# Second attention: routing in the last group's slots, and batch 1's last key block weighed in 16-bit halves

**Profile.** How to read it: one execution, slowest core, us unless ns; L and a number is a source line. 1 busy time by engine, 2 the same in 40 slices (tenths; PEclk the granted TensorE clock), 3 DMA queues, 4 the chain that set the end, 5 groups by cost and what they waited for, 6 DMA issues and landing times.

```text
span 376.3 us, 8203 instructions; the slowest of 8 cores (373.7 to 376.3 us)
## 1 busy us (share of the span) xinstructions
PE 353.5 (94%) x2802; PEld 201.3 (53%) x2802; DVE 262.2 (70%) x722; ACT 273.6 (73%) x626; POOL 207.0 (55%) x316
## 2 busy tenths in 40 slices
PE   6989999999999999998977998999999999999995
PEld 6456666656667666665544432223334236666663
DVE  3779665766665767666597988889998316666666
ACT  3679989989897999998645674666775765565562
POOL 6588888887899585688370536230000005656551
PEclk9989999999999999999999999999999999999999
DMA  6544653544344443234000003211111000001001
GB/s 137 206 117 115 163 137 84 143 115 130 87 108 107 97 101 84 56 80 93 1 1 2 0 16 38 48 29 16 29 17 28 17 0 2 1 2 30 3 0 30
DMA packets 26186, 23.20 MB, mean 62 GB/s; under 512 B 13728, under 2 KB 20128, under 8 KB 26144
## 3 DMA queue, kind: packets, MB, share of 16 engines
q1 hardware_dynamic: 25712, 22.27, 24.6%
q10 hardware_dynamic: 432, 0.39, 0.6%
HBM read 7.71 MB, written 0.52 MB: 22 GB/s over the span
## 4 chain that ended last, share of the span: by engine, by line
PE 67%; DVE 14%; ACT 9%; DMA 4%; issue 3%; POOL 2%; ACTq 0%; DVEq 0%
PE psum L1161 11%; PE psum L897 8%; PE psum L885 8%; PE psum L1701 7%; DVE at_neg_max L1902 6%; PE psum L1671 6%; PE psum L1172 6%; PE psum L866 5%; PE psum L1688 4%; PE psum L832 4%; ACT at_prob L976 4%; ACT at_probT L987 4%; PE psum L846 3%; DMA at_qmT<-packed_max 3%; DVE psum L1060 2%
## 5 line engine op out<-in xcount | busy, mean ns | idle before, releaser
L1902 DVE TENSOR_REDUCE at_neg_max<-psum 128x1 f32<-128x512 f32 x128 | 83.0, 684 | 13.3 <-PE psum L1671 13.0
L1855 ACT ACTIVATE at_probT<-psum 128x1024 f32<-128x1024 f32 x64 | 63.0, 1022 | 30.9 <-PE psum L1688 30.7
L1060 DVE CUSTOM_DVE_ANT_0 psum<-psum,causal 128x512 f32<-128x512 f32 (+3 forms) x128 | 58.9, 522 | 31.1 <-PE psum L866 31.1
L1074 POOL TENSOR_SCALAR at_prob<-at_prob,at_inv_total 128x128 f32<-128x128 f32 (+1 forms) x124 | 63.6, 531 | 29.6 <-DVE at_inv_total L1067 29.6
L976 ACT ACTIVATE at_prob<-psum,at_neg_max 128x512 f32<-128x512 f32 (+3 forms) x128 | 66.8, 545 | 10.4 <-DVE at_neg_max L1060 10.4
L1229 POOL TENSOR_TENSOR hidden_lo<-product,hidden_hi 128x512 f16<-128x512 f32 x33 | 37.6, 1157 | 38.2 <-ACT hidden_hi L1218 37.8
L1671 PE MATMUL psum<-keys,qT 128*128 128x512 f16 x128 | 45.3, 383 | 5.5 <-DVE at_neg_max L1902 4.1
L987 ACT ACTIVATE at_probT<-psum 128x512 f32<-128x512 f32 (+3 forms) x128 | 45.7, 451 | 1.2 <-PE psum L885 0.7
L885 PE MATMUL psum<-ident,at_prob 128*128 128x128 f32 x320 | 42.2, 280 | 0.9 <-POOL at_prob L1074 0.9
L866 PE MATMUL psum<-at_key,at_query 128*128 128x128 f16 (+7 forms) x256 | 40.9, 299 | 0.3 <-ACT at_prob L976 0.2
L1688 PE MATMUL psum<-at_qmT,keys 128*128 128x512 f16 x128 | 37.8, 380 | 2.3 <-DMA at_qmT<-packed_max 1.8
(11 more groups left out here) (240 smaller groups left out, 772.3 us busy)
## 6 DMA issues: line engine op xcount, KB each, us to landing
at_key<-at_halves SPq DMA_DIRECT2D x60, 128.0 KB, 2.4
at_query<-at_halves SPq DMA_DIRECT2D x60, 64.0 KB, 2.0
loaded_moe<-in_moe SPq DMA_DIRECT2D x4, 512.0 KB, 4.3
loaded_moe_down<-in_moe_down SPq DMA_DIRECT2D x2, 512.0 KB, 4.7
keys<-in_keys SPq DMA_DIRECT2D x4, 256.0 KB, 4.0
loaded_qk<-in_qk SPq DMA_DIRECT2D x3, 256.0 KB, 7.2
loaded_v<-in_v SPq DMA_DIRECT2D x1, 512.0 KB, 4.9
loaded_w<-in_w SPq DMA_DIRECT2D x1, 512.0 KB, 7.0
```

Of the source, the lines that this page charges most:

```text
L1060: op = dve.tensor_tensor_reduce(out=self.place[i], in0=self.place[i], in1=mask, scale=-1.0, scalar=-MASKED, op0=ALU.add, op1=ALU.min, accu ...
L1074: op = eng.tensor_scalar(prob, prob, self.inv_total[j][:, i:i + 1], 1.0, ALU.mult, ALU.mult)
L1855: act.activation(self.probT[group % 2][:, s, 2 * half:2 * half + 2, :].rearrange("p k t -> p (k t)"), self.s_bank[half], ACT.Exp, scale=RO ...
L1902: dve.tensor_reduce(self.neg_max[group % 2][:, t, s:s + 1], self.max_bank[n % 2], AX_X, ALU.max, negate=True).then_inc(self.max_done, 1)
```

**Timings so far.**

| what | value |
| --- | --- |
| time, median of 3 | 377.35 us (377.17 to 377.62) |
| profiled execution | 378.23 us; its span 376.3 us (slowest core; cores 373.7 to 376.3) |
| granted TensorE clock | 0.995 to 1.0 of full speed on all cores |
| busy, whole span | TensorE 353.5 us (94%), VectorE 262.2 (70%), ScalarE 273.6 (73%), GpSimd 207.0 (55%) |
| 270 to 280 us (groups 5 and 6) | TensorE 9.66 of 10 us, VectorE 9.43, ScalarE 7.01, GpSimd 0.45 |
| GpSimd, 128x512, float32 to a 16-bit half | rounded half 0.62 us, rest by subtraction 1.16 us |

**Reference program.**

```python
x = L0_attn_x                                   # 16 batches x 512 x 128, two batches per core
xn = layernorm(x)
x = x + causal_attention(xn) + gated_ffn(xn)    # layer 0
xn = layernorm(x)
x = x + attention1(xn) + experts(xn)            # layer 1

def attention1(x):                              # 16 heads of width 8
    q, v = x @ Wq.T, x @ Wv.T                   # heads split
    q = q * cos + rotate_half(q) * sin
    k_pos = cos + rotate_half(ones) * sin       # keys are a table
    attn = softmax(q @ k_pos.T * Dh ** -0.5)
    return (attn @ v) @ Wo.T + bo

def experts(x):                                 # 8 experts, top 2 per token
    multiplier, selected = sparsemixer(x @ router_w.T)   # two masked softmaxes
    dense_w = scatter(multiplier, selected)
    for e in range(8):
        h = silu(x @ w_gate[e].T) * (x @ w_up[e].T)
        out = out + dense_w[:, e:e + 1] * (h @ w_down[e].T)
```

**Modification.**

- Routing's 28 VectorE instructions (27 steps) move from behind the maxima of groups 5 and 6 to the ends of slots (7, 1), (7, 2) and (7, 3); ScalarE's two exponentials for it move behind the exponentials of (7, 1) and (7, 2).
- The transfers of batch 1's queries wait until group 2's second pair has landed.
- In groups 4 to 7 the last of four key blocks is weighed in 16-bit: GpSimd splits the probabilities of that block (each slot) and the values (once) into a rounded half and a rest; two passes then weigh [value half | value rest | ones] with both halves of the probabilities, so that `take_sums` adds the two value parts by one more reduction. GpSimd's packing stands between the splits. The column of ones moves from 8 to 16 in every strip.
- The experts' hidden halves share memory with the parts of even groups.

```diff
--- before.py
+++ after.py
@@ -158,7 +158,8 @@
             c.attention0 = Attention0(nc, c, ctx, layer0)
             c.beside = Beside(nc, c, ctx)
         c.attention1 = Attention1(nc, c, ctx)
-        c.hidden.append([[sb(f"hidden1_{k}_{n}", [P, SEQ], F16) for n in ("hi", "lo")] for k in range(NFH)])
+        first = c.attention1.parts[0]
+        c.hidden.append([[first[:, k, n, :] for n in range(2)] for k in range(NFH)])
         program(nc, c)
 
 
@@ -1545,8 +1546,12 @@
 
     PACK_HEADS = (4, 8, 12, 18)
     LAST = GROUPS - 1
+    ONES = 2 * DH
+    PARTS_FROM, PARTS_KEY = 4, NB - 1
     MOVED_FROM, QUERIES_BEFORE = 2, 3
-    ROUTING = (4, 0)
+    ROUTING = {(GROUPS - 1, 1): range(0, 9), (GROUPS - 1, 2): range(9, 19),
+               (GROUPS - 1, 3): range(19, Routing.STEPS)}
+    GATES = ((GROUPS - 1, 1), (GROUPS - 1, 2))
     WARM = ((0, 2), (0, 3))
 
     def __init__(self, nc, c, ctx):
@@ -1566,6 +1571,12 @@
         self.inv_total = sb("inv_total", [P, NB, GH])
         self.mixed = sb("mixed", [P, NB, H, DH])
         self.mixedT = sb("mixedT", [P, SEQ])
+        self.both = sb("both", [P, NB, GH, DH])
+        self.parts = [ctx.enter_context(nc.sbuf_tensor(f"at1_parts{n}", [P, GH, 2, SEQ], F16)) for n in range(2)]
+        self.val_parts = ctx.enter_context(nc.sbuf_tensor("at1_val_parts", [P, NB, H, STRIP], F16))
+        self.parts_hi, self.parts_made, self.val_hi, self.val_parts_made = map(
+            sem, ("parts_hi", "parts_made", "val_hi", "val_parts_made"))
+        self.summed = sem("summed")
 
         self.spare, self.y_bank = c.banks(0), c.banks(1)
         self.s_bank = [c.banks(2, 2), c.banks(4, 2)]
@@ -1582,10 +1593,7 @@
             sem, ("strips_copied", "values_ready", "inverted", "bias_added"))
 
 
-        self.routing_from = self.due(*self.ROUTING).stop
         steps = [(g, s) for g in range(GROUPS) for s in range(GH)]
-        self.routing_exp = [next(slot for slot in steps if n < self.due(*slot).stop)
-                            for n in (self.routing_from + 5, self.routing_from + Routing.PER_CHOICE + 5)]
         self.order = []
         for b in range(BATCH):
             for g, s in steps[:NG * GH]:
@@ -1697,9 +1705,17 @@
             pe.wait_ge(self.exp_done, 2 * GH * (group + 1))
 
             wait(pe, self.y_copied, group)
-        for s in range(GH):
-            mm = pe.matmul(self.y_bank[s * STRIP:(s + 1) * STRIP, :], self.val[:, key, g * GH + s, :],
-                           self.probT[group % 2][:, s, key, :], start=key == 0, stop=key == NB - 1)
+        if group >= self.PARTS_FROM and key == self.PARTS_KEY:
+            pe.wait_ge(self.val_parts_made, 1)
+            pe.wait_ge(self.parts_made, GH * (group - self.PARTS_FROM + 1))
+            for n in range(2):
+                for s in range(GH):
+                    mm = pe.matmul(self.y_bank[s * STRIP:(s + 1) * STRIP, :], self.val_parts[:, key, g * GH + s, :],
+                                   self.parts[group % 2][:, s, n, :], start=False, stop=n == 1)
+        else:
+            for s in range(GH):
+                mm = pe.matmul(self.y_bank[s * STRIP:(s + 1) * STRIP, :], self.val[:, key, g * GH + s, :],
+                               self.probT[group % 2][:, s, key, :], start=key == 0, stop=key == NB - 1)
         if key == NB - 1:
             mm.then_inc(self.y_ready, 1)
 
@@ -1881,8 +1897,8 @@
                         self.take(act, b, use, self.mixedT[:, :], self.spare)
                 self.exponentials(act, group, s, 0)
                 self.exponentials(act, group, s, 1)
-                if (group, s) in self.routing_exp:
-                    self.routing.scalar(act, self.routing_exp.index((group, s)))
+                if (group, s) in self.GATES:
+                    self.routing.scalar(act, self.GATES.index((group, s)))
                 if (g, s) == (0, GH - 1):
 
                     wait(act, self.y_ready, group)
@@ -1937,6 +1953,8 @@
     def move_maxima(self, sp):
         for group in range(self.MOVED_FROM, GROUPS):
             if group == self.QUERIES_BEFORE:
+
+                sp.wait_ge(self.maxima_turned, 16 * (self.moved_pair(group - 1, 1) + 1))
                 self.move_queries(sp, 1)
             for pair in range(2):
 
@@ -1955,11 +1973,20 @@
         g = group % NG
         dve.wait_ge(self.spare_filled, self.nth(at, f"sums {g}"))
         src = self.spare.rearrange("p (t h s) -> p t h s", t=NB, h=GH)
-        dve.reciprocal(self.inv_total[:, :, :], src[:, :, :, DH]).then_inc(self.inverted, 1)
-        dve.wait_ge(self.inverted, group + 1)
         inv = self.inv_total[:, :, :].rearrange("p t (h a) -> p t h a", a=1).broadcast_to([P, NB, GH, DH])
-        dve.tensor_tensor(self.mixed[:, :, g * GH:(g + 1) * GH, :], src[:, :, :, 0:DH], inv, ALU.mult
-                          ).then_inc(self.spare_emptied, 1)
+        mixed = self.mixed[:, :, g * GH:(g + 1) * GH, :]
+        if group >= self.PARTS_FROM:
+            both = self.both[:, :, :, :]
+            dve.reciprocal(self.inv_total[:, :, :], src[:, :, :, self.ONES]).then_inc(self.inverted, 1)
+            dve.tensor_reduce(both, src[:, :, :, 0:2 * DH].rearrange("p t h (n d) -> p t h d n", n=2), AX_X, ALU.add
+                              ).then_inc(self.summed, 1)
+            dve.wait_ge(self.inverted, group + 1)
+            dve.wait_ge(self.summed, group - self.PARTS_FROM + 1)
+            dve.tensor_tensor(mixed, both, inv, ALU.mult).then_inc(self.spare_emptied, 1)
+        else:
+            dve.reciprocal(self.inv_total[:, :, :], src[:, :, :, self.ONES]).then_inc(self.inverted, 1)
+            dve.wait_ge(self.inverted, group + 1)
+            dve.tensor_tensor(mixed, src[:, :, :, 0:DH], inv, ALU.mult).then_inc(self.spare_emptied, 1)
 
     def add(self, dve, at, b):
         dve.wait_ge(self.spare_filled, self.nth(at, "out"))
@@ -1982,8 +2009,6 @@
                               (n + 1 - self.NORM_FROM) * self.NORM_AFTER_EACH):
                 if 0 <= step < Norm.ROOT:
                     self.c.norm1.step(dve, 1, step, [self.c.ffn0.added], 1)
-            if 0 <= n - self.routing_from < Routing.STEPS:
-                self.routing.vector(dve, n - self.routing_from)
 
     def vector(self, dve):
         for group in range(GROUPS):
@@ -2009,6 +2034,8 @@
                 if not self.bunched(group):
                     self.vector_maxima(dve, due[1])
                 self.vector_maxima(dve, due[2] + due[3])
+                for step in self.ROUTING.get((group, s), ()):
+                    self.routing.vector(dve, step)
 
 
 
@@ -2017,7 +2044,34 @@
         pool.memset(self.zero[:, :, :, :], 0.0).then_inc(self.cleared, 1)
         pool.memset(self.val[:, :, :, :], 0.0).then_inc(self.cleared, 1)
         pool.wait_ge(self.cleared, 3)
-        pool.memset(self.val[:, :, :, DH:DH + 1], 1.0).then_inc(self.cleared, 1)
+        pool.memset(self.val[:, :, :, self.ONES:self.ONES + 1], 1.0).then_inc(self.cleared, 1)
+
+    def clear_parts(self, pool):
+        pool.memset(self.val_parts[:, :, :, :], 0.0).then_inc(self.cleared, 1)
+        pool.wait_ge(self.cleared, 5)
+        pool.memset(self.val_parts[:, :, :, self.ONES:self.ONES + 1], 1.0).then_inc(self.cleared, 1)
+
+    def part_values(self, pool):
+
+        hi, lo = self.val_parts[:, :, :, 0:DH], self.val_parts[:, :, :, DH:2 * DH]
+        val = self.val[:, :, :, 0:DH]
+        pool.wait_ge(self.cleared, 6)
+        pool.wait_ge(self.values_ready, BATCH)
+        pool.wait_ge(self.spare_emptied, self.nth(1, "values"))
+        pool.tensor_scalar(hi, val, 1.0, 1.0, ALU.mult, ALU.mult).then_inc(self.val_hi, 1)
+        pool.wait_ge(self.val_hi, 1)
+        pool.tensor_tensor(lo, val, hi, ALU.subtract).then_inc(self.val_parts_made, 1)
+
+    def part_probabilities(self, pool, group, s):
+        n = GH * (group - self.PARTS_FROM) + s + 1
+        prob = self.probT[group % 2][:, s, self.PARTS_KEY, :]
+        hi, lo = (self.parts[group % 2][:, s, k, :] for k in range(2))
+
+        pool.wait_ge(self.y_ready, group - 1)
+        pool.wait_ge(self.exp_done, 2 * GH * group + 2 * s + 2)
+        pool.tensor_scalar(hi, prob, 1.0, 1.0, ALU.mult, ALU.mult).then_inc(self.parts_hi, 1)
+        pool.wait_ge(self.parts_hi, n)
+        pool.tensor_tensor(lo, prob, hi, ALU.subtract).then_inc(self.parts_made, 1)
 
     def rotate(self, eng, lo, hi, rotating, n, done):
 
@@ -2084,6 +2138,7 @@
 
         c.norm1.newton(pool, 1)
         c.norm1.normalise(pool, 1)
+        self.clear_parts(pool)
         for b in range(1, BATCH):
 
             pool.wait_ge(self.spare_emptied, self.nth(b - 1, "queries"))
@@ -2091,9 +2146,15 @@
             self.rotate(pool, 0, H, self.rotating, 2 * b, self.rotated_ready)
             self.copy_strips(pool, b)
             self.add_bias(pool, b, range(NB))
+            for pair in range(2):
+                self.pack_pair(pool, b * NG, pair)
             for group in range(b * NG, (b + 1) * NG):
-                for pair in range(2):
```

(7 more changed lines are left out.)

**Effect.** Slower: a run takes 1.4% more time than it did.

The changed kernel takes 383.61 us (median of 6 runs), the kernel before 377.64 us on the same chip: ratio 1.0143, 95% interval 1.0118 to 1.0168, so 5 to 6 us slower. The profiled execution's slowest core spans 381.6 us where it was 376.3.

A forecast was written before the change was run, and what follows sets the result against it. Bound taken: TensorE and VectorE alternating on one chain in the second attention's last four groups. Terms 1.0 + 0.5 + 0.6 - 0.4 - 0.3 + 0.4 = 1.8 us off gave 375.6 us, range 374.4 to 377.0.

The forecast's parts named there:

- GpSimd's splits (1.8 us a slot) fit between its short packings: On GpSimd in groups 4 to 7: splitting, 1.8 us a slot, fits between short packings; no cost in the sum.
- Routing's 28 instructions at about 0.24 us fit into 7.9 us: In group 7: VectorE has 7.9 us idle, so routing's steps fit, back to back at about 0.24 us each.
- the input of the second gate: In group 7: comes only near 302 us, when ScalarE should be within its exponentials ending at 303.3; delays y's copy.
- the term of 0.4 us: In group 7: the delayed copy of y, which transposes wait for, loses the third block's saving and about 0.4 us more.
- Blocks in halves: Last key block weighed in about 0.45 us instead of 0.99; twice in groups 5 and 6, some 0.5 us off each.
- The saving in the last weighing: Fourth block in halves, in the 3.57 us block of weighing at 304.85 us: 0.5 us gained.
- Routing's leaving groups 5 and 6: 28 routing steps of 0.13 us each, half hidden, leave VectorE's work in groups 5 and 6: 0.6 us gained.
- The longer sums: The sums, made longer by the change, cost 0.3 us.
- Holding the queries back: Frees TensorE's 1.26 us wait for the pair ahead, but the next pair comes late: 0.4 us gained net.
- its strongest case: Slower ending: gates hold ScalarE 2 us in group 7, queries delay group 3's scores by 2 us: 378.8 us.

**Why the prediction was wrong.**

The forecast was 375.6 us (374.4 to 377.0), faster; measured were 383.61 us against 377.64.

**The main cause.** GpSimd's new splits (a block of 128x512 probabilities rounded to a 16-bit half in 0.62 us, and the rest by subtraction in 1.16 us) hold up VectorE's routing steps. In these traces a VectorE instruction that reads two tiles of SBUF and starts while a split runs goes on only when the split has ended: on the changed kernel's profiled core the long steps end 0.07 to 0.15 us after it. There such steps took 0.41, 0.51, 1.08 and 1.22 us instead of 0.2, and the multiplication behind the longer sums 1.01 instead of 0.29. With the splits alone added to the kernel before, and nothing read from them, it took 382.21 us (ratio 1.0107), and TensorE waited there for maxima behind such steps, not for GpSimd; with routing alone moved it took 378.43 us (1.0013, no change). In the changed kernel, with group 7's splits left out, 4.5 us came back (379.1 us), and every routing step was 0.20 to 0.23 us again. With routing put back beside the maxima while the splits stayed, it took 383.76 us: neither of the two places beside the splits helps. On the profiled core TensorE was 0.52 us ahead at the experts' first matmul; from there to the output projection it lost 3.61 us waiting for the copy of y, 1.26 in the last weighing, where its clock had fallen, and 0.84 at the longer sums, and stood 5.19 us behind.

The Trainium skill states this (it calls VectorE DVE) in "SBUF — State Buffer", section "Who interferes with whom": "A DVE instruction with two SBUF inputs contends with a GpSimd instruction that reads SBUF, not with one that only writes it", and whoever comes first holds the ports for the whole instruction. The traces agree: the 1.08 us step ended 0.08 us after the split of 1.16 us beside it, while the maxima, which read PSUM, stayed at 0.63 to 0.69 us beside splits (with the splits alone added). That an instruction of GpSimd that only writes would not hold VectorE up, no run here shows.

The trace of the kernel before already had such cases, outside the rows that the prediction read. VectorE, then GpSimd, of the kernel before:

```profile
228.74 1.20 DVE L1922 TENSOR_TENSOR packed_max<-at_neg_max,packed_max 128x8 f16<-128x8 f32 x1
...
236.73 0.63 DVE L1920 CAST packed_max<-at_neg_max 128x8 f16<-128x8 f32 x1
237.40 0.20 DVE L1922 TENSOR_TENSOR packed_max<-at_neg_max,packed_max 128x8 f16<-128x8 f32 x1
...
243.17 0.18 DVE L1920 CAST packed_max<-at_neg_max 128x8 f16<-128x8 f32 x1
...
228.62 1.26 POOL L2052 TENSOR_TENSOR rotated<-rotated,crossed 128x512 f32<-128x512 f32 x1
...
234.58 2.75 POOL L2067 TENSOR_TENSOR packed_max<-packed,zero 128x1536 f16<-128x1536 f16 x1 [3.47 <-DMA at_qmT<-packed_max]
```

The same subtraction of two SBUF tiles of 128x8 took 1.20 us beside a GpSimd instruction of 1.26, ending 0.06 us after it, and 0.20 us when GpSimd was idle. The cast of 128x8 reads only one tile; it took 0.63 us while GpSimd copied strips (234.58 to 237.33), ending 0.03 us after the copy, and 0.18 us when GpSimd was idle. So an instruction with one tile can be held up too.

Step by step:

- **"GpSimd's splits (1.8 us a slot) fit between its short packings": the step that failed.** It was true of GpSimd's own time: a split took 0.62 and 1.16 us, as read, and the packings came no later for it. But the question asked was only whether GpSimd had room, not what its running does to VectorE, and that stood at nothing in the sum. With the splits alone added it cost 4.1 us.
- **Routing's 28 instructions at about 0.24 us fit into 7.9 us; the input of the second gate (ScalarE's exponential for routing's second choice) near 302; 0.4 us lost.** The traces show 29 instructions. Without splits the rest came much as put: 0.26 us apart, second gate at 301.3, a wait of 0.56 us (routing moved alone). With the splits the gate came at 304.72, ScalarE waited 3.42 us with the last exponentials and the copy of y behind it, and TensorE lost 3.6 us (from 0.5 us ahead to 3.1 behind) on the profiled core. The chain by which the loss spreads was named, its size was not: the term of 0.4 us measured 3.6.
- **The clock: not in the sum.** From 308 to 311 us, behind its 3.44 us of idle time, TensorE ran at a granted clock of 0.5 (1.2 GHz); the last weighing took 4.7 us, where three blocks at 0.89 and one at 0.55, all at 1.0, make 3.2. That is 1.5 us more. Where TensorE waited 0.99 us (no splits in group 7) the clock stayed at 1.0.
- **Blocks in halves: 0.45 us each by estimate, 1.0 us for two in groups 5 and 6.** Right in kind and nearly in size: 0.55 us each, 0.44 us off the chain each. The saving in the last weighing, put at 0.5 us, is 0.34 by these times, and the fallen clock took it back.
- **Routing's leaving groups 5 and 6: 0.6 us.** The number came true: from 0.86 to 0.29 us behind over that stretch. In part that is luck, as 28 steps of 0.13 us, half of it hidden, would be 1.8 us, and 0.6 was put without a sum.
- **The longer sums: 0.3 us.** They measured 0.84 us, between the last transposes and the output projection. This interval is 4.3 to 4.5 us wherever sums come from two parts and 3.5 us in the runs that keep the old ones. The multiplication now has both inputs in SBUF, where one was in PSUM, and so it too waits for GpSimd: 0.77 us beside the experts' split of 1.16 us, where it took 0.29 before at the same place. That wait is 0.48 of the 0.84 us; the extra reduction by itself is near the 0.3 that was put.
- **Holding the queries back: 0.4 us gained net.** The sign was wrong. TensorE's stall for the pair ahead of the queries shrank by 0.2 us in the mean of the eight cores (0.5 at most), and the pair behind the queries came late as feared, for 1.3 to 1.4 us: 1.1 to 1.2 us lost in that stage on every core. Taking the wait out brought the stage back to 3.15 us from 4.37 on one core, but the whole time did not show it (383.19 us), as what TensorE loses for the copy of y varies by more from core to core.

The chance of 0.09 for slower, with 378.8 us as its strongest case, rested on too little: that case summed the two stalls that were foreseen, and left out the one thing that the change adds in quantity, 32 us of GpSimd work beside VectorE.

What stays open: which single step meets which split differs by core, and no run here fixes that order. ScalarE's waits for the two gates were 0.96 and 3.42 us on two cores of the changed kernel and 2.13 and 2.65 on six. TensorE's wait for the copy of y was 1.0 to 3.4 us over the eight cores: on three of those six it was only 1.0 to 1.1 us, and on one of the three the clock had already fallen to 0.5 from 302 to 304 us, in the experts' first matmuls, so that part of the loss lay there.

**What to carry to other kernels.**

Before work is given to an idle GpSimd, look at what VectorE runs at the same time: instructions with two SBUF tiles stretched here to the end of GpSimd's instruction, maxima from PSUM and reductions of one tile did not here, a cast of one tile did. A chain of short two-tile steps suffers most, as each can meet another long instruction. A gate that an in-order engine waits for should stand behind everything that others need from that engine: with the second gate behind the copy of y some 3 us came back. A wait on TensorE can cost more than itself: the 3.44 us here were followed by 3 us at half the clock, 1.5 us more. A transfer that is held back can move its stall to whoever queues behind it, here 1.1 us lost for 0.2 gained.

**What the runs showed of the hardware that was not expected.**

- A VectorE instruction of 0.2 us on two SBUF tiles took up to 1.22 us beside GpSimd instructions of 0.62 and 1.16 us; a reduction of one tile (0.21 us from 264.05 us, inside a rounding from 263.79 to 264.41, with the splits alone added) and the maxima from PSUM (0.63 to 0.69 us) did not change, while a cast of one tile of 128x8 took 0.63 us instead of 0.18 beside a GpSimd copy.
- The wait may go both ways: on two cores of the changed kernel GpSimd's rounding of 128x512 took 0.70 us instead of 0.62 where a routing step of 0.23 us had started at the same time (298.41 us on the profiled core).
- Four strips side by side in 16 bits, eight matmuls of 512 columns, took 0.55 us, where the eight matmul entries of the same block in 32 bits took 1.0.
